# Testing the FFN weights on GpSimd during the self attention instead of inside the first FFN chunk

**Profiler page.** One profiled execution on the slowest core, in us unless ns is written; L12 is line 12 of the kernel. 1 busy time (PEld: TensorE's weight loads), 2 busy tenths in 40 slices (PEclk: granted clock), 3 DMA queues, 4 the chain that ended last, 5 costly groups with the idle time before them and its releaser, 6 DMA issues. The chain is left out here.

```text
span 1628.9 us, 27125 instructions
## 1 busy us (share of the span) xinstructions
PE 1306.4 (80%) x8413; PEld 737.7 (45%) x8413; DVE 1052.4 (65%) x2078; ACT 885.6 (54%) x1547; POOL 221.1 (14%) x386
## 2 busy tenths in 40 slices
PE   5589999999987277699989999979425668874885
PEld 1222333333234033578878788854114333343663
DVE  4588888888826276543356666626988557744547
ACT  3357777777765166475666757526512336543232
POOL 0000000000000011020020202023660100022400
PEclk9579999999997699799999999989767769986897
DMA  8522222222102321132233434300000431104001
GB/s 289 150 59 58 62 63 60 64 62 63 54 1 61 99 73 36 39 104 93 89 119 127 155 123 160 123 8 1 0 0 1 112 69 54 46 14 146 7 1 65
DMA packets 84763, 118.52 MB, mean 73 GB/s; under 512 B 24777, under 2 KB 53834, under 8 KB 84178
## 3 DMA queue, kind: packets, MB, share of 16 engines
q1 hardware_dynamic: 84306, 116.58, 23.0%
q0 software_dynamic: 384, 1.05, 0.2%
HBM read 98.01 MB, written 19.30 MB: 72 GB/s over the span
## 5 line engine op out<-in xcount | busy, mean ns | idle before, releaser
L761 DVE TENSOR_REDUCE a_neg_max<-a_ps_max 128x1 f32<-128x1024 f32 x256 | 312.2, 1223 | 47.1 <-PE a_ps_max L626 31.8
L718 ACT ACTIVATE AT<-a_ps_ring 128x512 f32<-128x512 f32 x512 | 277.9, 595 | 84.8 <-PE a_ps_ring L634 83.4
L1652 PE MATMUL f_ps_h<-f_h_hi,f_w_hi 128*128 128x512 f32 x640 | 252.4, 394 | 9.5 <-DVE f_w_lo L1643 4.4
L1652 PE MATMUL f_ps_h<-f_h_lo,f_w_hi 128*128 128x512 f32 x640 | 251.1, 392 | 0.0
L626 PE MATMUL a_ps_max<-a_k_pairs,a_q_pairs 64*128 64x512 bf16 x512 | 191.4, 396 | 15.7 <-DMA a_k_pairs<-k_parts 9.5
L669 PE MATMUL a_ps_out<-AT,a_values 128*32 128x256 f32 x2048 | 164.5, 393 | 4.8 <-ACT a_out_raw L735 3.9
L630 PE MATMUL a_ps_ring<-a_q_pairs,a_k_pairs 64*128 64x512 bf16 x512 | 164.2, 385 | 1.3 <-DMA a_q_rest<-a_max_rows 0.8
L634 PE MATMUL a_ps_ring<-a_q_rest,a_k_rest 34*128 34x512 bf16 x512 | 161.9, 381 | 0.0
L1643 DVE TENSOR_TENSOR f_w_lo<-w_raw,f_w_hi 128x1024 fp32r<-128x1024 f32 (+1 forms) x96 | 111.7, 1165 | 52.9 <-ACT f_w_hi L1638 52.8
L1652 PEld LDWEIGHTS f_ps_h<-f_h_hi,f_w_hi 128*128 128x128 f32 x640 | 121.4, 190 | 39.0 <-DVE f_w_lo L1643 4.8
L1652 PEld LDWEIGHTS f_ps_h<-f_h_lo,f_w_hi 128*128 128x128 f32 x640 | 121.3, 189 | 25.1
(11 more groups left out here) (342 smaller groups left out, 2378.3 us busy)
## 6 DMA issues: line engine op xcount, KB each, us to landing
w_raw<-in_ffn_units SPq DMA_DIRECT2D x80, 512.0 KB, 3.2
a_q_pairs<-q_parts SPq DMA_DIRECT2D x128, 64.0 KB, 1.8
a_k_pairs<-k_parts SPq DMA_DIRECT2D x128, 64.0 KB, 1.8
qx_parts<-p_split_parts SPq DMA_DIRECT2D x32, 192.0 KB, 2.4
k_parts<-ps_split_parts SPq DMA_DIRECT2D x32, 128.0 KB, 2.4
a_k_rest<-k_parts SPq DMA_DIRECT2D x64, 64.0 KB, 1.8
w_raw<-in_ffn_w SPq DMA_DIRECT2D x16, 256.0 KB, 2.6
wmat<-in_wmat SPq DMA_DIRECT2D x1, 3584.0 KB, 15.1
```

Of the source, the lines that this page charges most:

```text
L718: act.activation(probs[:, t % EB, h * CH:(h + 1) * CH], ring[:, bank(f"S{t}{h}"), :], ACT.Exp).then_inc(exp_done, 1)
L761: dve.tensor_reduce(neg_max[:, n.ring(), m:m + 1], pm[:, m % 2, :], AX_X, ALU.max, negate=True).then_inc(max_done, 1)
L1652: mm = pe.matmul(out, w[:, slot, wcols], x, start=(first and n == 0), stop=(last and n == len(pairs) - 1))
```

**Timings so far.**

- Time, median of 3: 1628.12 us (1625.06 to 1629.11)
- Profiled execution, its own time: 1630.63 us
- Span of that execution: 1628.9 us
- Busy over the span: TensorE, VectorE, ScalarE, GpSimd: 80%, 65%, 54%, 14%
- Mean granted TensorE clock: 0.892
- Self attention, last GpSimd operation ends: at 470.79 us
- First FFN matmul: at 694.26 us, TensorE idle 4.42 us before it, until VectorE's first `f_w_lo`
- First FFN chunk's last matmul: starts at 817.06 us
- Matmuls of that chunk: 512 columns, 256 columns: 480, 96

**Task.**

```python
def _ternary(key, shape):
    return jax.random.randint(key, shape, -1, 2).astype(jnp.float32)
...
def _tlin(x, w, s):
    return jnp.einsum('bsi,oi->bso', x, w) * s
h = jax.nn.silu(_tlin(x, w1_w, w1_s)) * _tlin(x, w2_w, w2_s)
h = jax.nn.gelu(_tlin(h, h1_w, h1_s), approximate=False)
h = jax.nn.gelu(_tlin(h, h2_w, h2_s), approximate=False)
return _tlin(h, w3_w, w3_s)
...
x = _layernorm(x + _L0_attn_ref(x, ...), axis=-1)
x = _layernorm(x + _L0_xattn_ref(x, ctx_1024, ctx_1024, ...), axis=-1)
x = _layernorm(x + _L0_ffn_ref(x, ...), axis=-1)
```

**Patch.** The weight blocks are also loaded during the self attention, one in each of the first 24 slots, by the SyncE queue behind that slot's stack loads, into the ring of 3 that the FFN uses later. GpSimd takes the low 16 bits of each weight as a number and adds them to a running sum of 1024 columns, two slots after the slot that loaded them; after the last normalisation it adds the columns up in ten steps. The loops over slots of SyncE and GpSimd are written out. In the FFN the sums of ScalarE go, the test of the result runs before the first chunk, and TensorE's first chunk stands inside both branches.

```diff
...
@@ -512,6 +513,9 @@
         score_made, exp_done, pv_done = sem("score"), sem("exp"), sem("pv")
         out_read, out_turned, out_copied = sem("out_read"), sem("out_turned"), sem("out_copied")
         recip, filed, values_in = sem("recip"), sem("filed"), sem("values_in")
+        low_bits, low_half = sb("low_bits", [P, 1024], F32), sb("low_half", [P, 1024], F32)
+        low_sum, low_cast, weights_in = sem("low_sum"), sem("low_cast"), [sem(f"weights{r}") for r in range(RW)]
+        WIDE = UNITS - UNITS_D
         block = st.enter_context(nc.Block())
@@ -559,6 +563,11 @@
                         sp.dma_start(q_b[row:row + 1, r, half * CH:(half + 1) * CH],
                                      max_rows[first:first + NKT // 2, r, :]).then_inc(rows_in[r], 16)
 
+            def load_weights(u):
+
+                src = G.ffn_units[u] if u < WIDE else G.ffn_w3[u - WIDE]
+                sp.dma_start(G.w_raw[:, u % RW, 0:1024 if u < WIDE else 512], src).then_inc(weights_in[u % RW], 16)
+
             def load(n):
                 load_pairs(sp, n, G, q_a, k_a, pairs_in)
                 load_rest(sp, n, G, q_b, k_b, rest_in)
@@ -574,7 +583,12 @@
             for n in range(3):
                 load(Slot(0, n))
             rows(Slot(0, 0))
-            run_slots(sp, 0, SLOTS - 1, 1, SLOTS - 4, slot)
+            for c in range(SLOTS):
+                slot(Slot(0, c))
+                if c < UNITS:
+                    if c >= RW:
+                        sp.wait_ge(low_sum, c - RW + 2)
+                    load_weights(c)
 
         @block.gpsimd
         def _(pool):
@@ -582,11 +596,22 @@
             link(pool.tensor_copy(ident_b[:], G.ident[:]))
             link(pool.memset(values[:], 0.0))
             link(pool.memset(values[:, :, :, DH:DH + 1], 1.0))
+            pool.memset(low_bits[:], 0.0).then_inc(low_sum, 1)
 
             def copy_values(n):
                 if not n.known() or n.c >= 4:
                     pool.wait_ge(pv_done, n.times(NKT, -3 * NKT))
                 pool.tensor_copy(values[:, n.ring(), :, 0:DH], G.V[:, n.times(1), :, :]).then_inc(values_in, 1)
+
+            def collect_low_bits(u):
+
+                cols = 1024 if u < WIDE else 512
+                pool.wait_ge(weights_in[u % RW], 16 * (u // RW + 1))
+                half = G.w_raw[:, u % RW, 0:cols].bitcast(U16).rearrange("p (c two) -> p c two", two=2)[:, :, 0]
+                pool.wait_ge(low_sum, u + 1)
+                pool.tensor_copy(low_half[:, 0:cols], half).then_inc(low_cast, 1)
+                pool.wait_ge(low_cast, u + 1)
+                pool.tensor_tensor(low_bits[:, 0:cols], low_bits[:, 0:cols], low_half[:, 0:cols], ALU.add).then_inc(low_sum, 1)
 
             def normalise(s):
 
@@ -605,8 +630,17 @@
 
             copy_values(Slot(0, 0))
             copy_values(Slot(0, 1))
-            run_slots(pool, 0, SLOTS - 1, 2, SLOTS - 3, slot)
+            for c in range(SLOTS):
+                slot(Slot(0, c))
+                if 2 <= c < 2 + UNITS:
+                    collect_low_bits(c - 2)
             normalise(Slot(0, SLOTS - 1))
+            for step in range(10):
+                half = 512 >> step
+                pool.wait_ge(low_sum, UNITS + 1 + step)
+                pool.tensor_tensor(G.low_max[:] if half == 1 else low_bits[:, 0:half], low_bits[:, 0:half],
+                                   low_bits[:, half:2 * half], ALU.add).then_inc(low_sum, 1)
+            pool.wait_ge(low_sum, UNITS + 11)
             pool.wait_ge(filed, SLOTS)
 
         @block.tensor
@@ -1599,9 +1633,8 @@
         gate_lo_done = sem("gate_lo")
         made, gate_done, full_done, hi_done, lo_done = sem("made"), sem("gate"), sem("full"), sem("hi"), sem("lo")
         y_made, y_done, y_step, y_normed = sem("y_made"), sem("y_done"), sem("y_step"), sem("y_normed")
-        low_summed, exact_col, exact_row, exact_done = sem("low_sum"), sem("exact_col"), sem("exact_row"), sem("exact")
-        low_sum, low_abs = sb("low_sum", [P, UNITS], F32), sb("low_abs", [P, 1024], BF16)
-        low_all, exact_f = sb("low_all", [P, 1], F32), sb("exact_f", [1, 1], F32)
+        exact_col, exact_row, exact_done = sem("exact_col"), sem("exact_row"), sem("exact")
+        exact_f = sb("exact_f", [1, 1], F32)
         stats, mv, rstd = sb("stats", [P, 4, 6], F32), sb("mean_var", [P, 2, 4], F32), sb("rstd", [P, 2, 4], F32)
         NORM_STEPS = 2 + 4 + 9
         exact, exact_i = sb("exact", [P, 1], F32), sb("exact_i", [1, 1], I32)
@@ -1610,7 +1643,7 @@
         LOW = 16
 
         def each_chunk(eng, chunk):
-            chunk(0, False, True)
+            chunk(0, False)
             with eng.Fori(1, CHUNKS - 1) as c:
                 chunk(c, False)
             chunk(CHUNKS - 1, True)
@@ -1622,7 +1655,7 @@
                 src = G.ffn_units[u] if u < UNITS - UNITS_D else G.ffn_w3[u - (UNITS - UNITS_D)]
                 sp.dma_start(raw[:, u % RW, 0:n], src).then_inc(w_in[u % RW], 16)
 
-            def chunk(c, last, first=False):
+            def chunk(c, last):
                 for u in range(UNITS - RW * last):
                     sp.wait_ge(w_lo_done, c * UNITS + (u + 1))
                     load((u + RW) % UNITS)
@@ -1704,15 +1737,16 @@
                                                stop=(k == MB - 1 and n == len(pairs) - 1))
                     mm.then_inc(y_made, 1)
 
-            chunk(0, True)
             pe.wait_ge(exact_col, 1)
             pe.transpose(pp[0:1, 0, 0:P], exact[:], G.ident[:]).then_inc(exact_row, 1)
             pe.wait_ge(exact_done, 1)
             all_exact = pe.value_load(exact_i[0:1, 0:1], min_val=0, max_val=1)
             with pe.If(all_exact == 1):
+                chunk(0, False)
                 with pe.Fori(1, CHUNKS) as c:
                     chunk(c, False)
             with pe.Else():
+                chunk(0, True)
                 with pe.Fori(1, CHUNKS) as c:
                     chunk(c, True)
 
@@ -1730,14 +1764,6 @@
                     act.wait_ge(y_made, c * UNITS_D + (u - UNITS_A - 2 * UNITS_BC + 1))
                 split_hi(act, c, u + RW)
 
-            def sum_low(u):
-
-                act.wait_ge(w_lo_done, u + 1)
-                if u > 0:
-                    act.wait_ge(low_summed, u)
-                act.activation(low_abs[:, 0:cols(u)], w_lo[:, u % RW, 0:cols(u)].bitcast(F32), ACT.Abs,
-                               accum_out=low_sum[:, u:u + 1]).then_inc(low_summed, 1)
-
             def high(c, m):
 
                 act.wait_ge(full_done, c * 8 + (m + 1))
@@ -1759,8 +1785,6 @@
                             high(c, m - 1)
                     if u == UNITS_A - 1:
                         high(c, MB - 1)
-                    if first:
-                        sum_low(u)
                     free_hi(c, u, last)
                 for layer in range(2):
                     for m in range(MB):
@@ -1774,14 +1798,10 @@
                                        scale=G.ffn_s[:, 2 + layer, m:m + 1])
                         act.activation(h_hi[:, 1 - layer, m, :], pp[:, m % 4, :], ACT.Gelu,
                                        scale=G.ffn_s[:, 2 + layer, m:m + 1]).then_inc(hi_done, 1)
-                        if first:
-                            sum_low(UNITS_A + layer * UNITS_BC + m)
                         free_hi(c, UNITS_A + layer * UNITS_BC + m, last)
                 if not last:
                     split_x(c + 1)
                 for v in range(UNITS_D):
-                    if first:
-                        sum_low(UNITS_A + 2 * UNITS_BC + v)
                     free_hi(c, UNITS_A + 2 * UNITS_BC + v, last)
             split_x(0)
             for u in range(RW):
@@ -1838,10 +1858,8 @@
                         dve.tensor_scalar(G.X[:, c * 4 + q, :], x_new[:, q, :], mv[:, 0, q:q + 1], rstd[:, 0, q:q + 1], ALU.subtract,
                                           ALU.mult).then_inc(y_normed, 1)
 
-            def chunk(c, last, first=False):
+            def chunk(c, last):
                 def next_lo(u):
-                    if first:
-                        dve.wait_ge(low_summed, u + 1)
                     if not (last and u + RW >= UNITS):
                         split_lo(dve, c, u + RW)
                 for u in range(UNITS_A):
@@ -1859,24 +1877,20 @@
                         dve.tensor_tensor(h_lo[:, 1 - layer, m, :], full[:, m % 2, :],
                                           h_hi[:, 1 - layer, m, :].bitcast(F32), ALU.subtract).then_inc(lo_done, 1)
                         next_lo(UNITS_A + layer * UNITS_BC + m)
-                        if not first and layer == 0 and 1 <= m <= 5:
+                        if not (isinstance(c, int) and c == 0) and layer == 0 and 1 <= m <= 5:
                             finish(c - 1, m - 1)
                 if not last:
                     split_x(c + 1)
                 for v in range(UNITS_D):
                     next_lo(UNITS - UNITS_D + v)
-                if first:
-
```

(14 more changed lines are left out.)

**Outcome.** Change in run time: -2.4%.

The changed kernel takes 1587.69 us (median of 4, 1582.35 to 1590.92) against 1628.61 us before (median of 4). The ratio is 0.976, with a 95% interval of 0.9729 to 0.9791, so it is 34 to 44 us faster. Its profiled execution has a span of 1589.2 us, 39.7 us less than before.

What follows compares the result with a forecast made beforehand. The prediction took TensorE as the limit in the self attention and the FFN. From 1628.1 us it took off 44 us gained and added 5.6 us for the tree, giving 1590 us, range 1581 to 1605 us.

Steps and rivals of the forecast that it cites:

- The first chunk's third product: First FFN chunk: dropping one of three products saves 35.6 us for 160 matmuls and 3.6 us for 32 smaller ones.
- TensorE's idle time behind the first chunk: At the first FFN chunk's end: TensorE's 4.6 us idle, waiting for the test and its branch, goes away.
- The test costs nothing ahead of the first chunk: Start of the FFN: the test is hidden, as TensorE waits there for the first weight split anyway.
- ScalarE's sums were not a limit: First FFN chunk: ScalarE's sums go too, but ScalarE was not the limit; no gain counted.
- GpSimd's work in the slots: Self-attention slots: copy and add of 1024 columns take about 5 us of some 11.6 us; TensorE's pace stays.
- The tree behind the last normalisation: End of the self attention: ten GpSimd adds lie on the path, 4.0 + 1.7, about 5.6 us added.
- The sum: Whole kernel: 1628.1 us before, less 44 us gained, plus 5.6 us added, gives 1590 us.
- The way to the other side: Self attention: GpSimd work and block loads cost TensorE 2 us in each of 24 slots, giving 1638 us; slower: 0.03.

**Why the prediction was right.**

The forecast was 1590 us, within 1581 to 1605; measured were 1587.69 us. Its steps:

**The first chunk's third product, forecast at 39 us: right, and the main cause of the outcome.** The FFN weights are ternary values times eight, so their low parts are zero, and the first of four FFN chunks multiplied by them anyway: 160 matmuls of 512 columns that start 0.222 us apart, and 32 of 256 columns. With that product put back in the first chunk and all else as changed, the kernel took 1626.07 us, 38.4 us more than the changed kernel's 1587.69. In the traces the FFN took 369.9 us with it and 331.8 without, 38.1 us. The reasoning behind the step was that TensorE was busy without a gap in that chunk, so that each matmul taken out comes off the time in full.

**TensorE's idle time behind the first chunk, forecast at 4.6 us: right mechanism, a little small.** With the third product kept and only the test of the low parts moved ahead of the chunk and ScalarE's sums dropped, the FFN took 369.9 instead of 375.9 us, 6.0 us less; the four traces with the old FFN have 374.7 to 377.0 us, so this is good to about 1 us. From the first chunk's last matmul to the second's first it took 5.13 us with the test between them and 0.12 without. The idle time also cost clock: from 822 to 824 us, just behind the gap, the granted clock in the kernel before was 0.60, and from 824 to 826 us 0.54. The Trainium skill says in "TensorE: Matmul & The Clock Gate", under "What's actually happening", that the default state is the throttled one and that activity releases it. The trace agrees: the clock was 1.00 ahead of the gap, 0.60 right behind it, and 1.00 again from 826 to 828 us, with TensorE busy in between.

**The test costs nothing ahead of the first chunk: right.** VectorE ended it at 693.63 us, as ScalarE released its next work at 693.6, and from the start of ScalarE's first FFN work to the first FFN matmul it took 3.51 us, 3.50 before.

**ScalarE's sums were not a limit: right.** With three products and no sums, ScalarE busy 55 instead of 77 us in it, the first chunk took the same 123 us.

**GpSimd's work in the slots, forecast at about 5 us of 11.6 and free: free it was, the size was too large.** The conversion of the low halves to numbers (the cast) took 1.04 us and the add 2.36, together 3.40 us a slot. The forecast had priced both like the FFN's two-input subtraction, at 1.35 us for 512 columns. The Trainium skill has this split in "GPSIMD Engine Reference", section 4.1: operations with two inputs run at about half of VectorE's rate, those with one roughly at its rate; section 3.1 gives 2.6 cycles an element for two inputs, at 1.2 GHz an estimate of 2.2 us for 1024 columns before the fixed cost. The trace agrees: the add took 2.36 us, 1.9 times the 1.22 us that VectorE took for a two-input operation of 1024 columns in the FFN, and the cast, with one input, 1.04 us. That TensorE's slots don't feel it is shown by two kernels that differ in this work: GpSimd busy 33.06 against 5.10 of 100 us, TensorE busy 98.80 against 98.78, and the steady slots at a median of 11.47 against 11.46 us. The wrong size cost the forecast nothing, since GpSimd had room for either. VectorE's reductions kept their median of 1.224 us. The same page names under "Specifications" contention between GpSimd and VectorE's instructions in a 2-port mode or with two SBUF inputs; the reductions, which fill VectorE here, read one input, from PSUM, and the unchanged 1.224 us agrees.

**The tree behind the last normalisation (ten adds that sum up the columns), forecast at 5.6 us: right path, a little high.** The adds themselves took 4.0 us, as forecast, but only 0.7 us lay between them instead of 1.7. Together they took 4.7 us, from 468.84 to 473.55, and moved the next stage's start from 0.92 to 5.58 us behind the last normalisation. With the same tree placed behind slot 26, where GpSimd has 6 us to spare, the kernel took 1581.93 us, 5.8 us less than the changed kernel. The traces show 4.7 of these 5.8 us; the rest lies within the scatter of the five and four executions compared, which lie 6.1 and 8.6 us apart.

**Not foreseen: the written-out loop of SyncE.** The diff writes out the slot loops of SyncE and GpSimd, and the forecast passed over it. In the kernel before with only these loops written out, the steady slots took 11.50 us instead of 11.58 and the kernel 2.3 us less (interval 0.7 to 3.9, from the ratio 0.9986); with SyncE's alone 11.46 us, and 1.6 us less (0.2 to 2.9). The slot times are of one trace each. What exactly in SyncE's loop costs TensorE time stays open.

**The sum.** The forecast was 44 gained less 5.6 lost, 38 us. The runs say 38.1 + 6.0 + about 2 gained, 46 us, and 4.7 to 5.8 lost, 40 to 41 in all; 40.9 were measured. The 46 us stand by themselves in the kernel with the FFN's change and the loops but no work added to the self attention: 45.6 us under before (42.5 to 48.7). The misses are of 1 to 2 us each: the third product was put 1 us too high, the idle time 1.4 too low, the tree 0.9 too high, and the loops were left out. Against the 38 us of the third product they are small, and that is why the sum came out close.

The way to the other side, that GpSimd and the loads would cost TensorE 2 us in each slot, did not happen: the added self-attention work alone, with the old FFN, took 1631.06 us, 2.3 us above before (-0.5 to 5.2).

**What to carry to other kernels.**

Where the limiting engine is busy without a gap, price a change by the step between its instructions (here 0.222 us, not the 0.39 us that one matmul lasts) and count what is removed. Work given to a nearly idle engine was free inside the long stage here (3.40 us of an 11.5 us slot) and paid at its end (4.7 us): look at what that engine does after its last input has come, and put whatever needs no late input ahead of it. A run-time test of the data is worth making early, in a stage with slack, so that even the first pass can take the short way.

**What the runs showed of the hardware that was not expected.**

A loop on SyncE, which issues only DMAs, lengthened slots whose limit is TensorE: 11.58 us with the loop, 11.46 us with it written out, medians of twenty slots of one trace each. In time it is 1.6 us of 1632.7 (0.2 to 2.9).

The granted clock fell to half at the self attention's end whether TensorE stopped long or briefly. Ahead of the stage behind it TensorE stops for 6.21 us in the changed kernel, and for 1.54 us with the tree placed behind slot 26. Windows of 4 us from the start of its work in that stage, in the changed kernel:

```profile
474.00:478.00 4.00, 3.25 (x10) 1.93 (x11) 0.00 (x0) 1.19 (x2) 0.00 (x0) 0.50 0.00 0
478.00:482.00 4.00, 4.00 (x11) 1.75 (x9) 0.00 (x0) 1.18 (x2) 0.00 (x0) 0.50 0.00 0
482.00:486.00 4.00, 4.00 (x14) 1.87 (x13) 2.56 (x6) 0.60 (x1) 0.00 (x0) 0.96 0.00 0
```

and with the tree behind slot 26:

```profile
467.70:471.70 4.00, 3.25 (x10) 1.92 (x11) 0.00 (x0) 1.19 (x2) 0.00 (x0) 0.50 0.00 0
471.70:475.70 4.00, 4.00 (x15) 1.76 (x14) 0.00 (x0) 1.67 (x3) 0.00 (x0) 0.75 0.00 0
475.70:479.70 4.00, 4.00 (x19) 1.94 (x17) 3.48 (x12) 0.95 (x2) 0.00 (x0) 1.00 0.00 0
```

Both begin at half clock, 1.2 GHz. In the second window the engine is at 0.50 in the one and at 0.75 in the other, and it would be easy to put that down to the longer stop. The other traces do not bear it out. The second window, first with three products in the first chunk (the tree at the stage's end, a stop of 6.24 us), then in the kernel before (no tree, a stop of 1.55 us):

```profile
475.61:479.61 4.00, 4.00 (x14) 1.71 (x13) 0.00 (x0) 1.47 (x3) 0.00 (x0) 0.67 0.00 0
475.25:479.25 4.00, 4.00 (x14) 1.71 (x13) 0.00 (x0) 1.59 (x3) 0.00 (x0) 0.70 0.00 0
```

Over the eight traces of this case the second window has 0.50 to 0.67 behind the long stop and 0.63 to 0.83 behind the short one. The last of the stage's first 32 transpositions starts 18.5 to 19.2 us after the first behind the long stop, and 17.4 to 18.6 behind the short one. The ranges overlap, so a lasting cost of the longer stop is not shown. What is shown is that the short stop does not spare the clock, with the thinner work ahead of it (in the kernel before TensorE is busy 2.65 of the 4 us from 466 to 470 us): in seven of the eight traces the first 4 us run at 0.50 to 0.52, in the eighth at 0.74.
